# Eight-core macaron block: the dense stages cut by hidden units instead of tokens, and the threshold search spread over three engines

## The chip, the cores and the metric

The kernel runs on the 8 cores of one Trainium2 chip. Each core takes one of two batch entries of 1024 tokens (four cores repeat the work of the first layer on the same entry) and, in the last attention and the last mixture, its own quarter of heads and tokens. The metric is the device time in microseconds (us) of the slowest core, as the median of the runs shown. Engines: TensorE (PE in the rows; PEld is its weight load), VectorE (DVE), ScalarE (ACT), GpSimd (POOL), and SyncE (SP), which issues the transfers.

## What is computed

```python
x = x + 0.5 * _L0_ffn_ref(_layernorm(x))          # 8 experts, top 2, gelu
x = x + _L0_attn_ref(_layernorm(x), WQ, WK, WV, WO)   # 16 heads of 8, causal
x = x + 0.5 * _L0_ffn_ref(_layernorm(x))          # the same weights again
x = x + 0.5 * _L1_ffn_ref(_layernorm(x))          # experts: clean and perturbed
x = x + _L1_attn_ref(_layernorm(x))               # 16 heads of 64, causal
x = x + 0.5 * _L1_ffn_ref(_layernorm(x))
```

x is 2 x 1024 x 128. The first feed-forward is dense in its work: all 8 experts (128 to 512 to 128) are computed for all tokens and weighted by gates that are zero outside the top two. In the second layer the experts 1 to 7 share one perturbed copy of the weights W1, b1, W2, b2, which the kernel computes on the chip:

```python
a = jnp.abs(w); s = jnp.sort(a.ravel()); k = max(1, int(n * 0.1 / 2))
tier = jnp.where(a >= s[n - k], -1.0, jnp.where(a <= s[k - 1], 1.0, 0.0))
w_perturbed = w + 0.8 * w * tier
```

## The kernel before

The program is written by hand: each engine has its own instruction stream, and semaphores order the streams against each other. Work around the change stands in the order in which the Python code issues it.

*Stages.* They run one after the other: dense stage of the first layer, call 1; first attention; dense stage, call 2; mix 0 (the second layer's mixture, two experts, all tokens); second attention; mix 1 (two experts, the core's own 256 tokens). Each is preceded by a norm. GpSimd, VectorE and SyncE overlap parts of neighbouring stages.

*Dense stage.* `ffn_tensor`, `ffn_scalar`, `ffn_vector` and `ffn_gpsimd` loop over steps s, one expert e by one chunk c of 512 tokens, 16 steps in a call. Every fp32 product is made of three fp16 matmuls (high and low halves of both sides; helper `three`). In a step TensorE makes the hidden values of step s+1 in four PSUM banks (12 matmuls of 512 columns), and the output of step s (48 matmuls of 128 columns). ScalarE applies gelu to each bank twice, once to fp32 and once to fp16 (`h` and its high half `hH`). The low half hL = h - hH is made by VectorE for two of the four banks and by GpSimd for the other two (`POOL_LOWS`). VectorE then adds the gated output to x (four combines of 128 columns). In call 1 GpSimd also splits the weights of expert e+2 in two operations of 1024 columns (high, then low) after every second step.

*Threshold search.* The order statistics of the magnitudes are found bit by bit: 15 rounds on the upper 16 bits, one round that counts, 16 on the lower bits, 32 in all. In a round VectorE counts, for 8 thresholds (bottom and top of W1, W2, b1, b2), how many keys lie under the candidate `cand`: 8 operations with an accumulator over 512, 512, 4 and 1 keys, twice. One fp32 matmul with ones adds the counts over partitions, and in the next slot VectorE compares the total with the rank and updates `high` or `low` (`take`). Rounds 0 to 14 stand in call 1, 15 to 19 in the first attention (`COUNTS_AT`, `TOTALS_AT`), the others in call 2. `search_prepare` makes the magnitudes and the keys after call 1's first step on VectorE. When the search is over, GpSimd perturbs the weights (`perturb_gpsimd`, 28 operations), four per step from call 2's last steps on.

Of the kernel before, what the change touches and what calls it, by code (L numbers as in the profile page):

```python
# [35 lines left out]
E0 = 8  # L36
# [71 lines left out]
def build(nc, a):  # L108
    with ExitStack() as ctx:
# [51 lines left out]
        NS = 8  # L161
# [16 lines left out]
        NKEY = DFF + FC * D + 2 * FC  # L178
        key_high = sb("key_high", [P, NKEY], U16)
        key_low = sb("key_low", [P, NKEY], U16)  # L180
        key_in = sb("key_in", [P, 2 * NKEY], U16)
        miss = sb("miss", [P, 2 * NKEY], U16)
# [14 lines left out]
        load = sems("load", "x gate mix l0 a1 own")  # L197
# [24 lines left out]
        ff = carve([("h", 2 * FC * CH, F32), ("hH", 2 * FC * CH, F16), ("hL", 2 * FC * CH, F16),  # L222
                    ("u2", TOK, F32), ("hT", TOK, F32), ("t0", DFF, F32), ("t1", DFF, F32), ("t2", DFF, F32)])
        u2 = ff.u2.rearrange("p (t d) -> p t d", t=T)
        fh = ff.h.rearrange("p (s f n) -> p s f n", s=2, f=FC)
        fhH = ff.hH.rearrange("p (s f n) -> p s f n", s=2, f=FC)
        fhL = ff.hL.rearrange("p (s f n) -> p s f n", s=2, f=FC)
# [141 lines left out]
        POOL_LOWS = 2  # L369
        splits = sems("splits", "hi")  # L370

        def lows(ne):
            return FC - POOL_LOWS if ne == E0 else FC
# [13 lines left out]
        def load_halves(sp, f, e):  # L387

            if e >= WSLOTS:
                sp.wait_ge(f.y, NCH * (e - WSLOTS + 1))  # L390
            sp.dma_start(ws[:, e % WSLOTS, :, :, :].rearrange("p w h n -> p (w h n)"), kept[e]
                         ).then_inc(f.wload[e % WSLOTS], 16)
# [16 lines left out]
        def ffn_gpsimd(pool, call, f):  # L409

            def split(e):
                if e >= WSLOTS:
                    pool.wait_ge(f.y, NCH * (e - WSLOTS + 1))
                    pool.wait_ge(kept_sem[e % WSLOTS], 16 * (e // WSLOTS))
                pool.wait_ge(f.wload[e % 2], 16 * (e // 2 + 1))
                hi, lo = (ws[:, e % WSLOTS, :, j, :] for j in range(2))
                nc.gpsimd.tensor_copy(hi, wf[:, e % 2, :, :]).then_inc(splits.hi, 1)
                pool.wait_ge(splits.hi, e)
                nc.gpsimd.tensor_tensor(lo, wf[:, e % 2, :, :], hi, ALU.subtract).then_inc(f.wsplit, 1)

            if call == 0:
                split(1)
            for s in range(E0 * NCH):
                e, c = divmod(s, NCH)
                for q in range(lows(E0), FC):
                    pool.wait_ge(f.act, FC * s + q + 1)
# [1639 lines left out]
```

## Time and profile before

| | |
|---|---|
| time, median of 3 runs | 639.47 us (637.39 to 644.21) |
| profiled execution, span of its slowest core | 635.7 us; 3.8 us under the median |
| cores in that execution | 631.2 to 635.7 us |
| busy: TensorE, VectorE, ScalarE, GpSimd | 78%, 82%, 55%, 36% of the span |
| call 1 | first activations at 23.3 us, last combine starts at 149.2 us |
| call 2 | last combine starts at 464.3 us |

The span runs from the first to the last instruction of a core. Shares of busy time are means over all stages. The idle time that the rows give in brackets is that of the engine just before the row, with what ended it.

### The profile page before, as it was taken

What the parts mean: (1) busy time and instruction counts of PE and PEld (TensorE: products, weight loads), DVE (VectorE), ACT (ScalarE), POOL (GpSimd) and SP (SyncE); (2) the same over time, 40 slices, a digit from 0 to 9 for tenths busy, and PEclk for the clock granted to TensorE, in tenths of its full rate; (3) what the DMA queues carried; (4) which work ended last, traced back from release to release, by engine and by line L of the source; (5) the groups of instructions that cost most, each with busy time, mean ns of one, the idle gap of its engine ahead of it and who ended that gap; (6) DMA issues with size and microseconds to landing.
All of it is one profiled execution on the core that took longest, in us unless ns stands there. A gap on an engine that the chain in (4) does not pass through costs nothing.

```text
span 635.7 us, 11515 instructions; the slowest of 8 cores (631.2 to 635.7 us)
## 1 busy us (share of the span) xinstructions
PE 495.8 (78%) x4352; PEld 297.0 (47%) x4352; DVE 520.0 (82%) x1545; ACT 348.8 (55%) x541; POOL 228.1 (36%) x259
## 2 busy tenths in 40 slices
PE   0959798863669898999795899998837897769876
PEld 0636586542212233333243576765622673436654
DVE  4899999999659678878885799999888787678755
ACT  1739556650228354656652698587607803475936
POOL 3156545535500021222321143243597430735410
PEclk9979988996555599999989599899976987789997
DMA  6411120002030000000000011020000302222000
GB/s 151 134 66 68 67 68 35 35 2 99 4 96 1 1 1 2 1 3 1 1 2 1 1 36 34 35 68 2 1 9 10 83 1 50 51 51 51 3 2 9
DMA packets 11801, 21.13 MB, mean 33 GB/s; under 512 B 3289, under 2 KB 6114, under 8 KB 11618
## 3 DMA queue, kind: packets, MB, share of 16 engines
q1 hardware_dynamic: 11746, 20.41, 11.1%
q8 instruction: 34, 0.56, 0.4%
q14 instruction: 21, 0.17, 0.1%
HBM read 11.31 MB, written 4.33 MB: 25 GB/s over the span
## 4 chain that ended last, share of the span: by engine, by line
DVE 53%; PE 33%; ACT 7%; issue 3%; DMA 2%; POOL 2%; SPq 0%; ACTq 0%; POOLq 0%; DVEq 0%
DVE miss L1112 13%; DVE mx L984 7%; DVE arena L537 7%; PE psum L824 5%; PE psum L804 5%; DVE x L526 4%; PE psum L279 3%; PE psum L280 3%; PE psum L281 3%; PE psum L781 3%; DVE cand L1109 2%; DVE mx L1697 2%; DVE u L322 2%; ACT arena L909 2%; PE psum L337 1%
## 5 line engine op out<-in xcount | busy, mean ns | idle before, releaser
L505 ACT ACTIVATE arena<-psum,b 128x512 f32<-128x512 f32 (+1 forms) x152 | 106.0, 697 | 62.6 <-PE psum L281 62.6
L427 POOL TENSOR_TENSOR arena<-arena 128x512 f16<-128x512 f32 x64 | 76.9, 1208 | 137.9 <-ACT arena L506 137.7
L984 DVE TENSOR_REDUCE mx<-psum 128x1 f32<-128x512 f32 (+1 forms) x192 | 96.6, 552 | 30.1 <-PE psum L808 25.8
L279 PE MATMUL psum<-ws,arena 128*128 128x128 f16 x512 | 95.9, 229 | 18.4 <-DVE arena L537 15.9
L909 ACT ACTIVATE arena<-psum 128x1024 f32<-128x1024 f32 (+1 forms) x80 | 73.3, 939 | 61.3 <-PE psum L781 60.9
L506 ACT ACTIVATE arena<-psum,b 128x512 f16<-128x512 f32 (+1 forms) x152 | 106.7, 702 | 0.0
L280 PE MATMUL psum<-ws,arena 128*128 128x128 f16 x512 | 95.7, 228 | 0.0
L281 PE MATMUL psum<-ws,arena 128*128 128x128 f16 x512 | 95.6, 228 | 0.0
L943 POOL TENSOR_SCALAR_AFFINE_SELECT arena<-arena 128x256 f32<-128x256 f32 (+1 forms) x80 | 29.2, 365 | 142.6 <-ACT arena L909 142.5
L804 PE MATMUL psum<-arena 96*128 96x512 f16 (+1 forms) x192 | 65.6, 389 | 16.2 <-ACT arena L925 6.5
L537 DVE TENSOR_TENSOR arena<-arena 128x512 f16<-128x512 f32 (+1 forms) x88 | 68.1, 813 | 4.5 <-ACT arena L506 4.4
L279 PEld LDWEIGHTS psum<-ws,arena 128*128 128x128 f16 x512 | 53.2, 104 | 24.5 <-DVE arena L537 16.5
L1112 DVE TENSOR_SCALAR_CACHE_REDUCE miss<-key_in,cand 128x512 uint16<-128x512 uint16 (+2 forms) x128 | 52.7, 478 | 0.6
L280 PEld LDWEIGHTS psum<-ws,arena 128*128 128x128 f16 x512 | 52.7, 103 | 0.5
L281 PEld LDWEIGHTS psum<-ws,arena 128*128 128x128 f16 x512 | 52.8, 103 | 0.0
L337 PE MATMUL psum<-ident,u 128*128 128x128 f32 x42 | 13.0, 434 | 49.3 <-DVE u L322 49.1
L279 PE MATMUL psum<-uH,ws 128*128 128x512 f16 x128 | 50.4, 393 | 0.1
L280 PE MATMUL psum<-uH,ws 128*128 128x512 f16 x128 | 50.3, 393 | 0.0
L281 PE MATMUL psum<-uL,ws 128*128 128x512 f16 x128 | 50.2, 392 | 0.0
L1112 DVE TENSOR_SCALAR_CACHE_REDUCE miss<-key_high,cand 128x512 uint16<-128x512 uint16 (+1 forms) x120 | 49.4, 477 | 0.5
L781 PE MATMUL psum<-arena 128*128 128x512 f16 (+3 forms) x192 | 45.9, 339 | 2.7 <-ACT arena L909 2.5
L804 PEld LDWEIGHTS psum<-arena 96*128 96x128 f16 x192 | 15.7, 101 | 67.3 <-DVE mx L984 56.8
(301 smaller groups left out, 1140.6 us busy)
## 6 DMA issues: line engine op xcount, KB each, us to landing
wf<-in_W SPq DMA_DIRECT2D x8, 512.0 KB, 4.9
kept_halves<-ws SPq DMA_DIRECT2D x8, 512.0 KB, 2.9
ws<-kept_halves SPq DMA_DIRECT2D x8, 512.0 KB, 3.3
arena<-arena SPq DMA_DIRECT2D x24, 128.0 KB, 2.4
arena<-arena SPq DMA_DIRECT2D x24, 64.0 KB, 2.0
arena<-in_PJ SPq DMA_DIRECT2D x2, 512.0 KB, 5.9
x<-in_x SPq DMA_DIRECT2D x1, 512.0 KB, 8.0
arena<-mrow SPq DMA_DIRECT2D x20, 2.0 KB
```

The lines of the kernel that those rows point to most:

```text
L279: pe.matmul(out, lH, rH, start=start, stop=False, skip_group_check=skip)
L280: pe.matmul(out, lL, rH, start=False, stop=False, skip_group_check=skip)
L281: return pe.matmul(out, lH, rL, start=False, stop=stop, skip_group_check=skip)
L427: nc.gpsimd.tensor_tensor(fhL[:, s % 2, q, :], fh[:, s % 2, q, :], fhH[:, s % 2, q, :], ALU.subtract).then_inc(f.splitp, 1)
L505: nc.scalar.activation(fh[:, s % 2, q, 0:tk.width], pre, func, bias=bias)
L506: nc.scalar.activation(fhH[:, s % 2, q, 0:tk.width], pre, func, bias=bias).then_inc(f.act, 1)
L537: nc.vector.tensor_tensor(fhL[:, s % 2, q, 0:tk.width], fh[:, s % 2, q, 0:tk.width], fhH[:, s % 2, q, 0:tk.width], ALU.subtract).then_inc( ...
L781: m = nc.tensor.matmul(scores[u_ % 2][:, c:c + w_], km0[:, HG * gi + j, kt * P:(kt + 1) * P], q0[:, gi, q:q + w_], start=True, stop=True)
L804: m = nc.tensor.matmul(o_, q0[0:TERMS, gi, t * P:(t + 1) * P], km0[0:TERMS, HG * gi + j, (t - i0 - nb + 1) * P:(t - i0 + 1) * P], start=Tr ...
L909: nc.scalar.activation(p0[:, s % 2, j, 0:WIDTH[w]], scores[u_ % 2][:, 0:WIDTH[w]], ACT.Exp, scale=float(DH0) ** -0.5).then_inc(n.exp, 1)
L984: m = nc.vector.reduce_max(mx0[:, j, t, s_:s_ + 1], b[:, c_:c_ + nb * P], AX_X)
L1112: i = nc.vector.tensor_scalar(key(miss, j), key(key_high if r <= HIGH_BITS else key_in, j), against[:, j:j + 1], None, ALU.is_lt, ALU.add, ...
```

## The change

The dense stages of all four feed-forwards (both calls, mix 0, mix 1) are cut otherwise. A unit n is a quarter of an expert (128 hidden values) by all tokens of the stage: 1024, or 256 in mix 1. So a call has 32 units, a mix 8. Per unit TensorE makes 6 hidden matmuls of 512 columns in a pair of banks and 24 output matmuls, and an expert's output builds up in banks 6 and 7 over its four units; ScalarE's two activations are 1024 wide; VectorE makes the low half of the first 512 tokens and GpSimd of the other 512 (in the mixes VectorE makes all). TensorE computes two units ahead. The combines (eight of 128 columns) come once an expert, at unit 4e+5. GpSimd's weight split is cut into four operations of 512 columns, one after each unit from 2 to 25.

The search keeps 4 thresholds (bottom and top of W1 and W2) and 32 rounds, 18 in call 1 and 14 in call 2, at the units of `ROUND_UNITS`; none in the attention. In a round VectorE writes four masks of 512 in fp16 without an accumulator, TensorE adds each over the partitions with a 32-column block of ones, into four strips of bank 5, ScalarE sums the bank's rows into `tally`, VectorE spreads it to `cnt`, and the fp32 matmul with ones gives the totals. For b1 and b2 VectorE counts directly, for each of its values, how many are smaller (`count_fewer`, units 27 to 30 of call 2), from rows that two new transfers spread over the partitions (`brow`). All perturbing stands after call 2's last unit.

```diff
-        NS = 8
+        NS = 4
...
+        AHEAD_UNITS = 2
...
+            for n in range(units):
+                if n + AHEAD_UNITS < units:
+                    hidden(n + AHEAD_UNITS)
+                if search is not None:
+                    search_totals(pe, search, n + 1)
+                bias(n)
+                outputs(n)
+                if search is not None:
+                    search_sums(pe, search, n + 2)
...
+            half = tk.tiles * P if ne == E1 else POOL_HALF * CH
+            for n in range(units):
+                if n == 0 and gate[0] is not None:
+                    gate[0]()
+                for e in range(ne):
+                    if combined_at(e) == n:
+                        for c in range(tk.chunks):
+                            combine(e, c)
+                if search is not None:
+                    search_masks(dve, search, n)
+                dve.wait_ge(f.act, n + 1)
+                nc.vector.tensor_tensor(fhL[:, n % HB, 0:half], fh[:, n % HB, 0:half],
+                                        fhH[:, n % HB, 0:half], ALU.subtract).then_inc(f.split, 1)
+                if n == int(ne == E1) and gate[1] is not None:
                     gate[1]()
+                bias(n)
+                if search is not None:
+                    search_counts(dve, search, n)
+                if few and n in FEW_AT:
+                    count_fewer(dve, FEW_AT.index(n))
...
+            for n in range(E0 * FC):
+                s = slice(POOL_HALF * CH, TOK)
+                pool.wait_ge(f.act, n + 1)
+                nc.gpsimd.tensor_tensor(fhL[:, n % HB, s], fh[:, n % HB, s], fhH[:, n % HB, s],
+                                        ALU.subtract).then_inc(f.splitp, 1)
+                if call == 0 and n >= 2:
+                    e, step = divmod(n - 2, FC)
+                    if e + 2 < E0:
+                        (split_hi, split_lo)[step % 2](e + 2, step // 2)
...
-        COUNTS_AT = {51: 0, 54: 1, 61: 2, 65: 3, 69: 4, 73: 5}
-        TOTALS_AT = {53: 0, 60: 1, 64: 2, 68: 3, 72: 4}
...
+        ROUND_UNITS = [(2, 3, 4, 6, 8, 10, 11, 12, 14, 16, 18, 19, 20, 22, 24, 26, 28, 30),
+                       (2, 3, 4, 6, 8, 10, 11, 12, 14, 16, 18, 20, 22, 24)]
...
+            for j in range(NS):
+                nc.vector.tensor_scalar(mask[:, j, :], key_high[:, j % 2, :] if r <= HIGH_BITS else key_in[:, j, :],
+                                        against[:, j:j + 1], None, ALU.is_lt).then_inc(srch.mask, 1)
...
                 for j in range(NS):
+                    pe.wait_ge(srch.mask, NS * r + j + 1)
+                    i = nc.tensor.matmul(bank[5][32 * j:32 * j + 32, 0:DFF], ones16[:, :], mask[:, j, :],
+                                         start=True, stop=True)
+                i.then_inc(srch.sum, 1)
...
+                act.wait_ge(srch.sum, r + 1)
+                nc.scalar.activation(spare[:, :], bank[5][:, 0:DFF], ACT.Copy, accum_out=tally[:, 0:1]
+                                     ).then_inc(srch.tally, 1)
...
+                dve.wait_ge(srch.tally, r + 1)
+                nc.vector.tensor_scalar(cnt[:, :], ident[:, ::32], tally[:, 0:1], None, ALU.mult).then_inc(srch.cnt, 1)
...
+            for j in {0: (0,), 1: (1,), 2: (2,), 3: (3, 4)}[k]:
+                row = brow[:, 0:DFF] if j < FC else brow[:, DFF:]
+                mine_ = mb1a[:, j:j + 1] if j < FC else mb2a[:, 0:1]
+                for v, op in enumerate((ALU.is_lt, ALU.is_le)):
+                    i = nc.vector.tensor_scalar(mask[:, v + 2 * (j % 2), 0:row.shape[1]], row, mine_, None, op, ALU.add,
+                                                accum_out=fewer[:, v, j:j + 1])
...
+            at = [0 if v <= last_ else len(PERTURB) for v in range(E0 * FC + 1)]
```

VectorE in the middle of call 1, before: one step, from the split of h to the next.

```order
81 L537 TENSOR_TENSOR arena<-arena 128x512 [waits f0_act] x2
82 L526 SCALAR_TENSOR_TENSOR x<-psum,gw,x 128x128 [waits f0_x,f0_y]
83 L526 SCALAR_TENSOR_TENSOR x<-psum,gw,x 128x128 x3
84 L1088 TENSOR_TENSOR below<-psum,rank 128x8 [waits srch_tot]
85 L1089 SCALAR_TENSOR_TENSOR high<-below,high 128x8 [waits chain]
86 L1109 TENSOR_SCALAR cand<-high 128x8 [waits chain]
87 L1112 TENSOR_SCALAR miss,cnt<-key_high,cand 128x512 [waits chain]
...
93 L1112 TENSOR_SCALAR miss,cnt<-key_high,cand 128x1
94 L537 TENSOR_TENSOR arena<-arena 128x512 [waits f0_act] x2
```

VectorE at units 7 and 8 of call 1, changed: L565 is the split of h, L1162 spreads the row sum.

```order
82 L565 TENSOR_TENSOR arena<-arena 128x512 [waits f0_act]
83 L1104 TENSOR_TENSOR below<-psum,rank 128x4 [waits srch_tot]
84 L1105 SCALAR_TENSOR_TENSOR high<-below,high 128x4 [waits chain]
85 L1133 TENSOR_SCALAR cand<-high 128x4 [waits chain]
86 L1136 TENSOR_SCALAR mask<-key_high,cand 128x512 [waits chain]
87 L1136 TENSOR_SCALAR mask<-key_high,cand 128x512 x3
88 L565 TENSOR_TENSOR arena<-arena 128x512 [waits f0_act]
89 L1162 TENSOR_SCALAR cnt<-ident,tally 128x4 [waits srch_tally]
```

The counts followed the step's splits and combines and were waited for by one matmul only; the masks now stand between two splits, and counting ends with an operation behind a row sum.

TensorE in the middle of call 1, changed: L281 with 512 columns is the first of a unit's hidden matmuls, with 128 of its outputs; L1145 are the sums of the masks, L1169 the totals.

```order
174 L283 MATMUL psum<-ws,arena 128x128
175 L1145 MATMUL psum<-mask,ones 32x512 [waits srch_mask] x4
176 L281 MATMUL psum<-uH,ws 128x512 [waits f0_act]
...
182 L1169 MATMUL psum<-cnt,ones 128x4 [waits srch_cnt]
183 L281 MATMUL psum<-ws,arena 128x128 [waits f0_split]
...
195 L281 MATMUL psum<-ws,arena 128x128 [waits f0_splitp]
...
207 L281 MATMUL psum<-uH,ws 128x512 [waits f0_act,f0_wsplit]
```

Before, TensorE waited in a step for the splits, for `f.act` of the four banks and for `cnt` ahead of the outputs; it had no instruction that reads what VectorE makes for the search ahead of the next hidden matmuls. Now the sums of a round stand there.

## Rows read from the trace of the kernel before

**Rows 1.** The page's head and busy times: us, share of span, instructions.

```profile
span 635.7 us, 11515 instructions; the slowest of 8 cores (631.2 to 635.7 us)
PE 495.8 (78%) x4352; PEld 297.0 (47%) x4352; DVE 520.0 (82%) x1545; ACT 348.8 (55%) x541; POOL 228.1 (36%) x259
```

**Rows 2.** Chain that ended last, both calls: start us, us, what.

```profile
131.95 3.30 DVE miss L1112 x16
135.25 1.21 DVE arena L537 x2
...
139.07 3.30 DVE miss L1112 x16
...
149.20 1.03 DVE x L526 x4
...
439.27 3.30 DVE miss L1112 x16
...
446.27 3.30 DVE miss L1112 x16
...
464.34 1.14 DVE x L526 x4
```

**Rows 3.** Timeline of VectorE around search_prepare and call 2's gates: start, duration.

```profile
31.15 0.43 DVE L1066 TENSOR_SCALAR m1a<-m1f 128x512 int32<-128x512 int32 x1
...
40.44 1.29 DVE L537 TENSOR_TENSOR arena<-arena 128x512 f16<-128x512 f32 x2
...
367.34 2.25 DVE L537 TENSOR_TENSOR arena<-arena 128x512 f16<-128x512 f32 x2
```

**Rows 4.** Timeline of TensorE: first and last of 12 hidden, of 42 outputs.

```profile
118.11 0.38 PE L279 MATMUL psum<-uH,ws 128*128 128x512 f16 x1
...
120.48 0.38 PE L281 MATMUL psum<-uL,ws 128*128 128x512 f16 x1
...
122.67 0.22 PE L279 MATMUL psum<-ws,arena 128*128 128x128 f16 x1
...
124.96 0.22 PE L281 MATMUL psum<-ws,arena 128*128 128x128 f16 x1
```

**Rows 5.** Timeline of GpSimd and VectorE, 54 to 58 us.

```profile
54.49 2.46 POOL L419 TENSOR_TENSOR ws<-wf,ws 128x1024 f16<-128x1024 f32 x1
56.91 2.27 POOL L427 TENSOR_TENSOR arena<-arena 128x512 f16<-128x512 f32 x2
...
56.10 0.87 DVE L1089 SCALAR_TENSOR_TENSOR high<-below,high 128x8 f32<-128x8 f32 x1
57.01 1.08 DVE L1109 TENSOR_SCALAR cand<-high 128x8 f32<-128x8 f32 x1
```

**Rows 6.** Timeline of GpSimd, VectorE and TensorE, 97 to 116 us.

```profile
97.66 2.45 POOL L419 TENSOR_TENSOR ws<-wf,ws 128x1024 f16<-128x1024 f32 x1
...
97.11 3.55 DVE L537 TENSOR_TENSOR arena<-arena 128x512 f16<-128x512 f32 x2
...
100.71 0.29 PE L279 MATMUL psum<-ws,arena 128*128 128x128 f16 x1 [2.11 <-DVE arena L537]
...
115.58 0.23 PE L279 MATMUL psum<-ws,arena 128*128 128x128 f16 x1 [2.11 <-DVE arena L537]
```

**Rows 7.** Busy time by stretch: us, PE, PEld, DVE, ACT, POOL, granted clock, DMA share, GB/s.

```profile
100.00:101.00 1.00, 0.29 (x3) 0.29 (x4) 1.00 (x3) 0.78 (x2) 1.00 (x2) 0.58 0.09 37
```

**Rows 8.** Timeline of ScalarE: an fp32 1024-column exp; two gelus of 512.

```profile
119.02 0.69 ACT L505 ACTIVATE arena<-psum,b 128x512 f32<-128x512 f32 x1 [3.25 <-PE psum L281]
119.60 0.68 ACT L506 ACTIVATE arena<-psum,b 128x512 f16<-128x512 f32 x1
...
295.61 1.02 ACT L909 ACTIVATE arena<-psum 128x1024 f32<-128x1024 f32 x1 [0.33 <-PE psum L781]
```

**Rows 9.** Timeline of VectorE: the one-source u16 operation of round 16.

```profile
311.14 1.73 DVE L1095 TENSOR_SCALAR key_in<-key_high,high 128x512 uint16<-128x512 uint16 x8
```

**Rows 10.** Timeline of TensorE in the first attention: the totals of a round.

```profile
318.49 0.45 PE L1138 MATMUL psum<-cnt,ones 128*128 128x8 f32 x2 [2.20 <-DVE miss L1112]
```

More of the change, by code:

```diff
@@ L195, in build @@
         l0m = sb("l0m", [P, HG], F32)
-        load = sems("load", "x gate mix l0 a1 own")
+        load = sems("load", "x gate mix brow l0 a1 own")
         const = sems("const", "ident ones zero mask maskb identb l0 spare vone")
@@ L409, in ffn_gpsimd @@
         def ffn_gpsimd(pool, call, f):
[L411 to L419, printed above, removed]
@@ L476, in ffn_tensor @@
+                    m.then_inc(f.y, 1)
+            units = ne * FC
             hidden(0)
-            for s in range(len(order)):
-                if s == 0 and gate:
-                    gate[0]()
-                if s + 1 < len(order):
-                    hidden(s + 1)
-                if s == 0 and gate:
-                    gate[1]()
-                if search is not None and s > 1:
-                    search(s - 2)
-                bias(s)
-                outputs(s)
-            bias(len(order))
@@ L594, in outer, with at @@
                 m.then_inc(f.b2, 1)
-            def at(s):
-                for part, steps in ((gates, plan.gates), (outer, plan.outer)):
-                    for c, s_ in enumerate(steps):
-                        if s == s_:
+            def at(n):
+                for part, units in ((gates, plan.gates), (outer, plan.outer)):
+                    for c, n_ in enumerate(units):
+                        if n == n_:
                             part(c)
@@ L1044, in attn0_vector @@
             add()
-        srch = sems("srch", "cnt tot done")
+        srch = sems("srch", "mask sum tally cnt tot done few")
         HIGH_BITS, LOW_BITS = 15, 16
@@ L1132, in search_tensor, with take @@
-        def search_tensor(pe, rounds):
-            def slot(m):
-                r = rounds[0] + m
-                if r < rounds[1]:
-                    pe.wait_ge(srch.cnt, r + 1)
-                    nc.tensor.matmul(bank[5][:, 0:NS], ones[:, :], cnt[:, :], start=True, stop=True).then_inc(srch.tot, 1)
-            return slot
-        MOE_ROUNDS = E0 * NCH - 1
-        SEARCH = [(0, MOE_ROUNDS), (MOE_ROUNDS, MOE_ROUNDS + ATTN_ROUNDS), (MOE_ROUNDS + ATTN_ROUNDS, ROUNDS)]
+        def take(dve, r):
+            dve.wait_ge(srch.tot, r + 1)
+            if r == HIGH_BITS:
+                link(dve, nc.vector.tensor_tensor(rank[:, :], rank[:, :], bank[5][:, 0:NS], ALU.subtract))
+                return
+            value = high if r < HIGH_BITS else low
+            link(dve, nc.vector.tensor_tensor(below[:, :], bank[5][:, 0:NS], rank[:, :], ALU.is_le))
+            link(dve, nc.vector.scalar_tensor_tensor(out=value[:, :], in0=below[:, :], scalar=bit_of(r),
+                                                     in1=value[:, :], op0=ALU.mult, op1=ALU.add))
```

377 lines of the change are left out of this document (189 added, 188 removed).

## The prediction

> **What bounds the kernel now.** I began with the page's head: the profiled execution spans 635.7 us on its slowest core, 3.8 us under the median of 639.5 (637.4 to 644.2 over three runs), so the sum below is made in span time and its difference put on the median. VectorE is busy 82% and TensorE 78% [rows 1]. Then the chain of waits, since shares mix stages. In both calls of the first layer's dense stage the chain is almost all VectorE: sixteen counting rows (3.30 us), two splits of h (1.21), four combines (1.03), the rest of the round, and again; a step takes 139.07 - 131.95 = 7.1 us late in call 1 and 446.27 - 439.27 = 7.0 late in call 2 [rows 2]. The last combine of call 1 starts at 149.20 and of call 2 at 464.34; VectorE leaves search_prepare at 40.44 and call 2's gates at 367.34 [rows 2, 3].
>
> TensorE comes second. At full clock twelve matmuls of 512 columns start within 120.48 - 118.11 = 2.37 us, one per 0.215, and 42 of 128 columns within 124.96 - 122.67 = 2.29, one per 0.056 [rows 4], so a step (12 and 48 of them) costs 2.6 + 2.6 = 5.25 us, about 5.7 with the totals. Up to 1.4 us a step could go before TensorE binds.
>
> The third view, GpSimd's and VectorE's rows in one window, decides my forecast. At 56.10 the 8-element update of high takes 0.87 us and at 57.01 the 8-element cand 1.08; each lasts until a GpSimd operation ends (54.49 + 2.46 = 56.95; the first of the two from 56.91, at about 58.05) [rows 5]. At 97.11 two splits that need 1.21 take 3.55, with GpSimd's weight split beside them, and TensorE waits 2.11 us for the second [rows 6]. So one of the two engines stands still for the other's whole instruction, and between two dependent VectorE operations the other gets in again. The counting rows are not held: sixteen take 3.30 in every step of the chain, whatever GpSimd does. The work that the change removes is thus the work that never collides. The Trainium skill ("SBUF - State Buffer", the terms at its start) says of the port pair shared by VectorE and GpSimd that the loser fully blocks for the full instruction; the trace agrees. "VectorE: DVE Perf Modes" (Mode 4x_2P) says a 16-bit one-source operation between SBUF tiles uses both read ports; by this the new masks would be held and the old sums not.
>
> **The change, part by part.** In the new order I call "pair" a unit with a round and one without. Calls 1 and 2 have 18 and 14 rounds in 32 units; before there were 15 and 12 in 16 steps, and 5 in the first attention.
>
> *Free prices.* hidden(n): 6 x 0.215 = 1.3 us; outputs(n): 24 x 0.055 = 1.3. ScalarE's 512 columns follow at 0.58, 1024 take 1.02 in the attention's exp [rows 8], so a unit's two activations take 2.1 (bounds 2.0 and 2.3). VectorE's split 0.6; taking a total and making cand 0.6 (139.07 less 135.25 + 1.21 + 1.03 is 1.58, one hold of about 1.0 within). A mask has no row of its own. Nearest is key_in's one-source u16 operation: eight in 1.73 us, four of them of 512 [rows 9], so 0.22 to 0.43 each; I take 0.3, 1.2 for four. If unpacked, it is 0.6 like a 512-wide split. The four sums stand on different column strips; I take 0.25 us after the last mask, 0.2 to 0.9 being the bounds (one matmul, four in a row). Totals 0.4 [rows 10]. ScalarE's row sum, 0.6 by the 512-column row, lies beside hidden.
>
> *The new ring.* TensorE has sums(m) ahead of hidden(m+1), and VectorE makes masks(m) only behind split(m-1), which waits for ScalarE's unit m-1. So from activation m-1 to activation m+1 everything is in series: split 0.6, take and cand 0.6, masks 1.2, sums 0.25, hidden 1.3, activations 2.1, handovers 0.1: 6.15 us a pair. TensorE's own work is 5.25 + 0.25 + 0.4 = 5.9. Free of GpSimd, a pair would thus beat a step by 0.9.
>
> *GpSimd in the ring.* Its half of the split wakes on the same activation as VectorE's. Two take 2.27 [rows 5], one 1.14. It runs behind VectorE's 0.6 and holds the update of high: 1.14 less the 0.15 of the PSUM compare, +1.0. I see nothing to hide this: 7.15 a pair. In call 1, units 2 to 25 add a piece of the next weights behind it (the 1024-wide subtract is 2.45 with its own holds [rows 6], so 1.1 in odd units, about 0.5 for the cast in even ones), which can hold cand and a mask; and the split of unit m comes about 3.1 us after that of m-1, just as the masks start at 3.3: another 1.14. All of it gives 6.15 + 1.0 + 1.6 + 1.14 = 9.9. How much of this arrives? Before, call 1 takes 149.20 - 40.44 = 108.8 and call 2 464.34 - 367.34 = 97.0. Of the 11.8 between them three rounds explain about 5 (7.0 against 5.3, each), so some 7 of the 20 us of six weight splits got through, a third. The new order has more than twice as many VectorE operations that can be held, so I take half of the 1.6 (0.8) and a third of the 1.14 (0.4): 8.35 a pair in units 2 to 25 of call 1, bounds 7.15 and 9.9.
>
> *Rounds in neighbouring units* (three triples in call 1, two in call 2) add the way sums, row sum, cnt, totals, take, masks: about 3.7 free, 4.2 with one hold, near half a pair in call 1; in call 2 four such gaps cost 16.8.
>
> *Call 1.* The gates end at 31.15 and preparing takes to 40.44 [rows 3]. Now five absolute values (1.4, and one hold of 1.0), two copies (1.27 each as held) and memsets, 5.1 us: 36.2. The brow loads are queued with the program's first transfers, long before 31 us, and cost nothing; if they landed late, their delay would add. Split, cand, masks: first masks at 38.3. Then 12 x 8.35 = 100.2 and two pairs at 7.15 = 14.3: masks of unit 30 at 152.8. Behind them 0.25 + 1.3 + 0.4 + three outputs 4.0 = 5.95: the last combine starts at 158.8, not 149.20: +9.6.
>
> *Call 2.* From 367.2, first masks at 369.2; 16.8 and nine pairs at 7.15 = 64.4: 450.4. Behind: 0.25 + 1.3 + 0.4, nine outputs (12.0) and six hiddens (7.8), 21.75: 472.1 for 464.34: +7.8. Perturbing, now after unit 31, runs beside the norms and mix 0's first units; its 16 operations of 512 columns, at 1.1 or more, and 12 small ones end 20 to 27 us later, about when mix 0 comes to expert 1. Cost zero, up to +4 if not. The direct bias counts in units 27 to 30 are two to four each, at most 0.8 us (a quarter of 3.30), with no round beside them: hidden under TensorE's 2.6 a unit.
>
> *First attention.* Without rounds, TensorE's 2.20 us wait for a count at 318.49 goes [rows 10], with it perhaps 1 to 2 us at a lower clock behind it, as after the wait in [rows 6, 7], and five totals (0.3 each): -5, bounds -2 and -7. Next late is TensorE's own score and value work.
>
> *Mix stages.* Eight units for four steps (and for two): a shorter drain and bias sums put earlier, against one more table load in mix 1: -1.5, bounds -4 and +3.
>
> **Sum:** +9.6 + 7.8 - 5 - 1.5 = +10.9, which on 639.5 gives **650.4 us**. About 1% either way (6.4 us) is what a measurement of this kernel can tell from no change. With the bounds of the unknown prices this case alone reaches from 642 to 662.
>
> **Rivals.** (1) *Only the split holds.* The weight pieces fall on combines, which read PSUM and are not held: 7.15 in call 1 also, 12 x 1.2 = 14.4 less: 636 (628 to 642). For it: only a third got through before. Against: the update and cand follow within 0.1 us of each other, just where [rows 5] show two holds in a row. (2) *The ring runs free and TensorE binds*: GpSimd's part starts early or late enough, 6.15 a pair; 14 pairs and 11 pairs save another 25: 611 (605 to 627). For it: total work of each engine falls under the span. Against: both splits have one releaser. (3) *All four operations enter and the clock falls.* TensorE then idles 3.5 us a pair. After its 2.11 us wait the granted clock was 0.58 in the microsecond that it resumed, close to its lower level (half of 2.4 GHz); after an equal wait the first matmul at 115.58 took 0.23 us, not the 0.29 of 100.71, so it does not fall each time [rows 6, 7]. At half clock hidden costs 1.3 more, half the time 0.65: 10.55 a pair, 12 x 2.2 = 26 more: 677 (662 to 687). Unpacked masks (the change not doing what it says) end near 670 too. The point that decides is the pair in call 1: below 7.3 the kernel gets faster, above 8 slower.
>
> **Numbers.** Forecast 0.44, rival 1 0.22, rival 2 0.18, rival 3 0.16. The range 618 to 672 leaves out half of rival 2 and about half of rival 3. Faster than 633: rival 2 and half of rival 1, 0.30; within 1%: 0.22, the rest of rival 1 and the low end of the forecast; slower 0.48.
>
> **What would show it.** In the changed profile: two units of call 1 between 12 and 18 apart by 8.35 us; update of high or cand at about 1 us in nearly every round; TensorE waiting 1.5 to 3.5 us for a mask; masks of 0.3 to 0.4 us when free, over 1 when held; call 2 at 7.15 with short waits; no wait for a count in the attention. Wrong would be a GpSimd that yields, or masks that are not held.

## The result and the profile after

The changed kernel takes 697.47 us (median of four runs, 694.58 to 699.96), the kernel before 638.63 (637.39 to 644.21) in runs beside it: ratio 1.090, 95% interval 1.084 to 1.096. The forecast was 650.4, range 618 to 672. The direction was right; the time lies above the whole range. Some executions of any of these kernels are some per cent longer, with a lower granted clock on one die; the times below are of the others.

The page of the changed kernel (compare [rows 1]):

```profile
span 696.2 us, 11382 instructions; the slowest of 8 cores (688.1 to 696.2 us)
PE 536.8 (77%) x4480; PEld 303.0 (44%) x4480; DVE 478.3 (69%) x1188; ACT 354.9 (51%) x462; POOL 241.3 (35%) x274
...
PE 44%; DVE 40%; ACT 9%; issue 4%; DMA 2%; SPq 0%; POOL 0%; ACTq 0%; DVEq 0%
...
L1145 PE MATMUL psum<-mask,ones 128*32 128x512 f16 x128 | 39.4, 441 | 42.6 <-DVE mask L1136 42.4
```

VectorE has 42 us less work (478 for 520), as the change intends, and the span is 60.5 us longer. Over the whole span no engine is near its limit, and the chain changes engines all the time. The last row names the new wait: TensorE stands idle 42.4 us before its 128 mask sums, until VectorE's masks come.

Stage by stage, from the same events in both traces (core 1, span time):

| stage | before | after | difference | forecast |
|---|---|---|---|---|
| start to the last combine of call 1 | 149.2 | 187.3 | +38.1 | +9.6 |
| from there to the first split of the norm ahead of call 2's gates | 205.3 | 201.4 | -3.8 | -5 |
| from there to the last combine of call 2 | 109.9 | 130.9 | +21.0 | +7.8 |
| mix 0 | 54.1 | 54.7 | +0.6 | -1.5 with mix 1 |
| second attention | 98.0 | 98.4 | +0.4 | 0 |
| mix 1 to the end | 19.2 | 23.6 | +4.4 | |

Core 1 has the longest call 1. The mean differences over the eight cores are +35.0, -3.1, +18.8 and, for all behind call 2, +7.0.

The timeline of VectorE in call 1 (start, duration; compare [rows 5, 6, 9]) shows two rounds, units 24 and 26, every operation between them included:

```profile
140.36 0.69 DVE L565 TENSOR_TENSOR arena<-arena 128x512 f16<-128x512 f32 x1 [3.94 <-ACT arena L524]
140.97 0.15 DVE L1104 TENSOR_TENSOR below<-psum,rank 128x4 f32<-128x4 f32 x1
141.16 0.93 DVE L1105 SCALAR_TENSOR_TENSOR high<-below,high 128x4 f32<-128x4 f32 x1
142.12 1.08 DVE L1133 TENSOR_SCALAR cand<-high 128x4 f32<-128x4 f32 x1
143.24 2.39 DVE L1136 TENSOR_SCALAR mask<-key_high,cand 128x512 f16<-128x512 uint16 x4
145.55 0.68 DVE L565 TENSOR_TENSOR arena<-arena 128x512 f16<-128x512 f32 x1
147.05 0.23 DVE L1162 TENSOR_SCALAR cnt<-ident,tally 128x4 f32<-128x4 f32 x1 [0.82 <-ACT spare L1154]
149.52 2.16 DVE L548 SCALAR_TENSOR_TENSOR x<-psum,gw,x 128x128 f32<-128x128 f32 x8 [2.24 <-PE psum L283]
151.60 1.08 DVE L565 TENSOR_TENSOR arena<-arena 128x512 f16<-128x512 f32 x1
152.60 0.15 DVE L1104 TENSOR_TENSOR below<-psum,rank 128x4 f32<-128x4 f32 x1
152.78 0.93 DVE L1105 SCALAR_TENSOR_TENSOR high<-below,high 128x4 f32<-128x4 f32 x1
153.75 2.08 DVE L1136 TENSOR_SCALAR mask<-key_high,high 128x512 f16<-128x512 uint16 x4
```

Masks to masks is 10.5 us here. Four masks take 1.14 us when free (elsewhere in the same trace) and 2.39 and 2.08 here; high takes 0.93 for 0.16, cand 1.08 for 0.17, the split 1.08 for 0.69. GpSimd's timeline of the same stretch has the operations that they wait for: a half of h, a weight piece, the next half and the next piece, one behind the other without a gap:

```profile
140.41 1.66 POOL L435 TENSOR_TENSOR arena<-arena 128x512 f16<-128x512 f32 x1 [6.30 <-ACT arena L524]
142.03 1.15 POOL L423 TENSOR_TENSOR ws<-wf,ws 128x512 f16<-128x512 f32 x1
143.19 1.15 POOL L435 TENSOR_TENSOR arena<-arena 128x512 f16<-128x512 f32 x1
144.28 0.67 POOL L419 CAST ws<-wf 128x512 f16<-128x512 f32 x1
```

high ends with the first of these (142.07 and 142.09), cand with the second (143.18 and 143.20), the masks take 2.39 while the third and fourth run. The chain of waits (start, us, what; compare [rows 2]) names what the forecast's ring lacked: in every second pair it runs through TensorE's outputs and the combine of the expert before.

```profile
104.81 1.19 PE psum L1145 x4
...
107.47 0.39 PE psum L1169 x2
...
108.85 1.89 DVE x L548 x7
...
111.49 0.94 DVE high L1105
...
112.66 1.52 DVE mask L1136 x2
...
115.71 0.54 PE psum L281
116.25 0.43 PE psum L282
```

The last rows also show the clock: after its wait for the held masks of 112.66 TensorE runs 512 columns in 0.43 us, its lower level, where [rows 4] have 0.215. From 40 to 150 us the granted clock was 0.91, and 1.00 from 420 to 450 in call 2 (the next two rows; columns as in [rows 7]). The kernel before, in the third row, had 0.93 from 40 to 150, so the lower clock is mostly not new. Mix 1, last, on ScalarE's timeline: after two units the exponential of the gates and two table loads stand ahead of the other six, which then come one by one. Before, all eight pairs of 256 columns were done ahead of the gates (622.38 to 628.8) and one table load stood behind them.

```profile
40.00:150.00 110.00, 91.35 (x781) 55.65 (x778) 75.84 (x175) 57.67 (x76) 49.99 (x44) 0.91 0.13 44
420.00:450.00 30.00, 27.14 (x249) 17.25 (x247) 19.55 (x56) 20.07 (x28) 10.60 (x7) 1.00 0.07 23
```

```profile
40.00:150.00 110.00, 90.43 (x930) 67.78 (x930) 107.01 (x397) 62.34 (x106) 50.17 (x39) 0.93 0.12 44
```

ScalarE in mix 1 of the changed kernel:

```profile
682.56 1.28 ACT L1292 ACT_TABLE_LOAD   x1
683.85 0.21 ACT L1292 ACTIVATE ga<-ga 128x16 f32<-128x16 f32 x1
684.08 1.28 ACT L523 ACT_TABLE_LOAD   x1
```

### The profile page after: what moved, and what is told of

It reads as the page before. It is cut to its first block, busy times and chain, and to the rows that moved or that the text cites. A ratio compares the mean times of both kernels' runs of the same rounds, so it can differ in the third digit from the quotient of the medians.

```text
span 696.2 us, 11382 instructions; the slowest of 8 cores (688.1 to 696.2 us)
## 1 busy us (share of the span) xinstructions
PE 536.8 (77%) x4480; PEld 303.0 (44%) x4480; DVE 478.3 (69%) x1188; ACT 354.9 (51%) x462; POOL 241.3 (35%) x274
## 4 chain that ended last, share of the span: by engine, by line
PE 44%; DVE 40%; ACT 9%; issue 4%; DMA 2%; SPq 0%; POOL 0%; ACTq 0%; DVEq 0%
DVE mx L999 7%; PE psum L281 6%; PE psum L282 6%; PE psum L283 6%; PE psum L843 5%; DVE x L548 5%; PE psum L823 5%; DVE mask L1136 4%; PE psum L1145 4%; DVE arena L565 4%; PE psum L800 3%; DVE u L324 2%; ACT arena L523 2%; ACT arena L524 2%; DVE mx L1742 2%
## 5 line engine op out<-in xcount | busy, mean ns | idle before, releaser
L435 POOL TENSOR_TENSOR arena<-arena 128x512 f16<-128x512 f32 x64 | 88.7, 1386 | 200.1 <-ACT arena L524 197.0
L523 ACT ACTIVATE arena<-psum,b 128x1024 f32<-128x1024 f32 (+1 forms) x80 | 84.1, 1051 | 69.3 <-PE psum L283 69.0
L565 DVE TENSOR_TENSOR arena<-arena 128x512 f16<-128x512 f32 (+2 forms) x80 | 69.7, 872 | 50.0 <-ACT arena L524 49.6
L281 PE MATMUL psum<-ws,arena 128*128 128x128 f16 x512 | 89.2, 219 | 4.4 <-DVE arena L565 2.9
L282 PE MATMUL psum<-ws,arena 128*128 128x128 f16 x512 | 89.1, 219 | 0.0
L283 PE MATMUL psum<-ws,arena 128*128 128x128 f16 x512 | 89.0, 219 | 0.0
L524 ACT ACTIVATE arena<-psum,b 128x1024 f16<-128x1024 f32 (+1 forms) x80 | 83.5, 1044 | 0.0
L1145 PE MATMUL psum<-mask,ones 128*32 128x512 f16 x128 | 39.4, 441 | 42.6 <-DVE mask L1136 42.4
L281 PEld LDWEIGHTS psum<-ws,arena 128*128 128x128 f16 x512 | 52.7, 103 | 9.4 <-DVE arena L565 4.2
L548 DVE SCALAR_TENSOR_TENSOR x<-psum,gw,x 128x128 f32<-128x128 f32 x144 | 39.1, 343 | 24.4 <-PE psum L283 24.3
L281 PE MATMUL psum<-uH,ws 128*128 128x512 f16 x128 | 55.8, 436 | 0.0
L282 PE MATMUL psum<-uH,ws 128*128 128x512 f16 x128 | 55.2, 431 | 0.0
L282 PEld LDWEIGHTS psum<-ws,arena 128*128 128x128 f16 x512 | 50.1, 98 | 2.5
L283 PEld LDWEIGHTS psum<-ws,arena 128*128 128x128 f16 x512 | 50.1, 98 | 0.0
L1154 ACT ACTIVATE spare<-psum 128x512 f16<-128x512 f32 x32 | 19.1, 597 | 60.3 <-PE psum L1145 60.3
```

The costliest lines, as they stand in the source:

```text
L281: pe.matmul(out, lH, rH, start=start, stop=False, skip_group_check=skip)
L282: pe.matmul(out, lL, rH, start=False, stop=False, skip_group_check=skip)
L283: return pe.matmul(out, lH, rL, start=False, stop=stop, skip_group_check=skip)
L435: nc.gpsimd.tensor_tensor(fhL[:, n % HB, s], fh[:, n % HB, s], fhH[:, n % HB, s], ALU.subtract).then_inc(f.splitp, 1)
L523: nc.scalar.activation(dst, pre, func, bias=bias)
L524: nc.scalar.activation(dstH, pre, func, bias=bias).then_inc(f.act, 1)
```

## The experiments

Some of the kernels below leave work out: they show what that work costs and are no usable versions. Two explanations stood against each other at first: GpSimd's operations stop VectorE's short ones (holding), or the place of the masks in TensorE's order makes a long ring whoever holds what (placement); the clock and the units themselves were the rivals. "Pair" below is the mean of the same seven pairs of call 1 (units 8 to 10, 12 to 18, 20 to 26), from the starts of the masks on core 1; the changed kernel has 9.88.

**Less GpSimd work.** GpSimd's half of the low parts left out (8 of its 512 columns stay):

```diff
+                if n >= HB:
+                    s = slice(POOL_HALF * CH, POOL_HALF * CH + 8)
```

> The changed kernel, but from unit 3 of each call GpSimd subtracts only 8 of its 512 columns of h (its half of the low parts is left out); its weight pieces stay. Theory A (GpSimd's half holds VectorE's small updates, cand and masks): 1.2 to 1.5 us less per pair in both calls, so call 2 saves 12 to 16 us and call 1 15 to 22, and the kernel ends near 665. Theory B (the pair is long because combine, split, masks and four serial sums stand in series, the holds matter little): under 8 us in all, above 689.

Measured 662.19 (one execution), 35 us less than the changed kernel; pair 7.68. In call 2, where GpSimd has no weight pieces, the mean of the nine pairs falls from 7.75 to 7.04. So the halves cost 0.71 a pair there, where the forecast had 1.0, and the ring without them is 7.04 and not 6.15.

Weight pieces left out, for experts 3 to 7:

```diff
+                c = slice(0, DFF if e < WSLOTS else 8)
-                nc.gpsimd.tensor_copy(ws[:, e % WSLOTS, w, 0, :], wf[:, e % 2, w, :]).then_inc(splits.hi, 1)
+                nc.gpsimd.tensor_copy(ws[:, e % WSLOTS, w, 0, c], wf[:, e % 2, w, c]).then_inc(splits.hi, 1)
```

> The changed kernel, but for experts 3 to 7 of call 1 each of GpSimd's four weight pieces covers 8 columns instead of 512 (these weights are left unsplit); its half of the low parts stays. Call 2 should not change. Theory A (the pieces explain why a pair takes 9.92 us in call 1 and 7.75 in call 2): pairs of units 6 to 24 fall to 7.8 to 8.3, call 1 saves 16 to 22 us, the kernel ends near 677. Theory B (the pair of call 1 is longer for the clock, 0.91 against 1.00 in call 2, and for the DMA traffic): under 5 us less, above 692.

Measured 680.19 (ratio to before 1.066, 1.057 to 1.074), -17; pair 7.76, call 2 unchanged.

Both:

> Both edits together: GpSimd's half of the low parts is 8 columns from unit 3 of each call, and the weight pieces of experts 3 to 7 are 8 columns (those parts are left out). This is the ring without GpSimd. If the terms of the free ring were right (6.15 us a pair), call 1's pairs of units 6 to 24 and call 2's take 6.2 to 6.4 and the kernel ends near 645 (640 to 650). If a part was left out of the ring (the combine of the expert before, 2.16 us, in every second pair; the sums in series, 0.9 instead of 0.25), they take 6.8 to 7.4, call 2 saves under 10 us, and the kernel ends between 655 and 668.

Measured 652.14 (1.022, 1.014 to 1.030), -45; pair 7.18. So either kind of GpSimd work alone costs 0.5 to 0.6 us a pair over 7.18, and the two together 2.7. The rows above suggest why: together GpSimd's operations follow each other without a gap, and each VectorE operation meets the next one. The free ring is 7.18 and not 6.15. VectorE's timeline without GpSimd, a pair without a combine:

```profile
79.60 1.14 DVE L1140 TENSOR_SCALAR mask<-key_high,cand 128x512 f16<-128x512 uint16 x4
80.66 0.68 DVE L569 TENSOR_TENSOR arena<-arena 128x512 f16<-128x512 f32 x1
...
84.84 0.69 DVE L569 TENSOR_TENSOR arena<-arena 128x512 f16<-128x512 f32 x1 [2.66 <-ACT arena L528]
85.45 0.68 DVE L648 TENSOR_TENSOR x<-x,psum 128x512 f32<-128x512 f32 x1
...
86.43 0.17 DVE L1137 TENSOR_SCALAR cand<-high 128x4 f32<-128x4 f32 x1
86.64 1.14 DVE L1140 TENSOR_SCALAR mask<-key_high,cand 128x512 f16<-128x512 uint16 x4
```

7.04 us, of which 0.60 is the bias row (L648) that stands in the ring twice in a call; pairs with nothing extra take 6.44 (0.3 over the forecast's sum), pairs with a combine 6.9 to 7.4, and one 8.27. From 40 to 122 us the granted clock is 1.00 here, 0.99 and 0.98 with one kind of GpSimd work, and 0.92 with both (0.91 to 150 us). An estimate from these: a mean of 0.91 between the levels 1 and 0.5 is 18% of the pair's 9.88 us, 1.8 us, at the lower level, where the same columns take twice as long; so at most 0.9 of the 2.7 us is the clock.

**The same cut in the kernel before.**

> The kernel before with GpSimd cut as in the changed kernel's run that took 652 of 697: from step 2 of each call its low parts are 8 columns each, and the weight splits of experts 3 to 7 a few columns (those parts are left out). The prediction read a third of GpSimd's weight work as having got through in call 1 of this kernel, some 7 us. Theory A (counting rows are never held, so the old step suffers little): 6 to 16 us less, 622 to 632. Theory B (GpSimd holds the old step as much as the new pair): 35 us or more less, about 600; then the changed kernel's loss is not one of holding.

Measured 614.92 (0.959, 0.946 to 0.971), some 26 us less, more than theory A allowed and less than B. By the means over the cores call 1 loses 16 us and call 2 11.5; the changed kernel lost 33 and 10 by the same cut. So GpSimd costs both kernels the same in call 2, and the difference lies in call 1. (On cores 0 and 1 the clock was only 0.83 and 0.82 from 40 to 130 us, on the others 0.96 and 0.97; these others lose 18 us in call 1.) VectorE's groups in call 1, first of the kernel before, then without GpSimd (busy us, mean ns):

```profile
L1112 DVE TENSOR_SCALAR_CACHE_REDUCE miss<-key_high,cand 128x512 uint16<-128x512 uint16 (+1 forms) x80 | 32.9, 477 | 0.4
L537 DVE TENSOR_TENSOR arena<-arena 128x512 f16<-128x512 f32 x20 | 17.1, 893 | 0.0
...
L1109 DVE TENSOR_SCALAR cand<-high 128x8 f32<-128x8 f32 x10 | 5.3, 531 | 0.3
L1089 DVE SCALAR_TENSOR_TENSOR high<-below,high 128x8 f32<-128x8 f32 x10 | 3.6, 358 | 0.3
```

```profile
L1114 DVE TENSOR_SCALAR_CACHE_REDUCE miss<-key_high,cand 128x512 uint16<-128x512 uint16 (+1 forms) x76 | 31.3, 478 | 0.3
L539 DVE TENSOR_TENSOR arena<-arena 128x512 f16<-128x512 f32 x18 | 12.0, 707 | 0.0
...
L1091 DVE SCALAR_TENSOR_TENSOR high<-below,high 128x8 f32<-128x8 f32 x10 | 1.7, 167 | 0.3
...
L1111 DVE TENSOR_SCALAR cand<-high 128x8 f32<-128x8 f32 x9 | 1.5, 171 | 0.3
```

The counting rows have the same mean (477 and 478 ns over two widths; the 512-column ones alone 743 ns from 40 to 150 us in both) with and without GpSimd: never held. The splits, cand and high are held. Operations that read PSUM are not: a combine takes 339 ns with GpSimd and 342 without. The new masks are held: 512 ns mean for 40 masks between 76 and 154 us, against 350 without GpSimd. The Trainium skill ("VectorE: DVE Perf Modes", Mode 4x_2P) has a 16-bit one-source operation use both read ports, and the trace, where the masks are held, agrees. So GpSimd's work, with the clock that goes with it, costs the old kernel 26 us and the new one 45: about 20 of the 59 us between them. Neither trace has a wait of TensorE for GpSimd in call 1, so this is the price of what GpSimd does to VectorE.

**TensorE's order.** Sums of unit n+1 behind hidden(n+2), totals behind outputs(n):

```diff
                 if search is not None:
-                    search_totals(pe, search, n + 1)
+                    search_sums(pe, search, n + 1)
                 bias(n)
                 outputs(n)
                 if search is not None:
-                    search_sums(pe, search, n + 2)
+                    search_totals(pe, search, n + 1)
```

> The changed kernel with one edit on TensorE in the two calls: the four sums of unit n+1 stand behind hidden(n+2) and the totals behind outputs(n), instead of totals ahead of outputs(n) and the sums of unit n+2 behind them. All is still computed. Theory A (the masks stand in a ring: activation, split, take, masks, sums, next hidden, activation): with the masks out of that ring a pair of units (changed kernel: 9.92 us in call 1, 7.75 in call 2) falls to 6.5 to 7.2 us, call 1 saves 33 to 40 us and call 2 6 to 10, and the kernel ends near 655 us (645 to 665). Theory B (the stopped time is GpSimd's and VectorE's own, wherever the sums stand on TensorE): the pairs lose under 1 us, and the kernel stays above 682. Theory C (TensorE's lower clock sets the pace of call 1): no change either, above 690.

Measured 685.31 (1.074, 1.071 to 1.077), -12, nearer to theory B: pair 8.86. And without GpSimd:

> The changed kernel with TensorE's order changed (sums of unit n+1 behind hidden(n+2), totals behind outputs(n)) and without GpSimd (its half of the low parts and the weight pieces of experts 3 to 7 cut to 8 columns, those parts left out). Without GpSimd alone the pair took 6.9 to 7.1 us and the kernel 652. Theory A (that rest is still the ring, TensorE waits in it): with the masks out of the ring too, the pair falls to TensorE's own 5.9 to 6.4 us, and the kernel ends near 637 (630 to 643). Theory B (it is VectorE's and TensorE's own work, with waits for combines): no more than 4 us under 652.

Measured 637.22 (1.000, 0.999 to 1.002), -15 against the 652 without GpSimd alone; pair 6.38, TensorE's own 5.9 nearly reached. Placement is thus worth 12 to 15 us with or without GpSimd, and GpSimd's work 45 to 48 in either order; they add up. With GpSimd's work left out and the ring opened the changed kernel is even with the whole kernel before, but still 22 us above the kernel before with the same GpSimd work left out (614.92). That is about what the units cost, the next point.

**Without search.** What the units alone are worth (rounds left out of each kernel):

> The changed kernel without any search round (masks, sums, row sums, counts, totals and the updates are left out; preparing, the bias counts and perturbing stay). It shows what the units alone are worth. Theory A (the loss is all in the search's chain): a unit takes TensorE's 2.64 us or little more (up to 3.0 with the wait for a combine), call 1's last combine starts near 125 us instead of 187, call 2 saves 22 to 30 us, and the kernel ends near 610 (600 to 618). Theory B (the units themselves are slow, for GpSimd's halves and weight pieces hold the splits and the output banks wait for combines): 3.5 us or more a unit in call 1, above 630.

> The kernel before without any search round (counts, totals and updates left out everywhere, the first attention too; preparing and perturbing stay). Counterpart of the run above. From TensorE's 5.25 us a step against 7.1: call 1 loses about 20 us, call 2 12, the attention 3 to 5; near 604 (598 to 612). If it lies under the changed kernel without search, the units cost something by themselves; if above, they gain.

Measured 619.16 (0.972, 0.968 to 0.976) and 592.85 (0.931, 0.925 to 0.936). The units lose 26 us by themselves, which the forecast had at nothing. The means over cores 4 to 7 differ by +3 us to the end of call 1, +11 in call 2, +6 in mix 0 and +2.5 behind it. On core 4 both run the same 999 matmuls from the first split of call 2's norm to its last combine: 107.15 us in the units and 95.02 in the steps. TensorE is busy 97.19 and 94.13 of them, so it idles 10.0 and 0.9 us; the granted clock is 0.93 and 0.95. Most of the 12 us is thus idle time. It lies at the start (4.7 us, to 345 us of the trace), where only two units of 2.6 us are ahead while VectorE computes gate weights, at outputs that wait for both combines (1.05; each bank is used for every expert), and at the end (4.4, from 420 us on), where both chunks finish together. The rounds then cost 78 us in the units (697 - 619) and 45 in the steps (638 - 593).

**Counting rows in the units.** Four rows with a sum into cnt; no masks for TensorE, no row sum:

```diff
-                nc.vector.tensor_scalar(mask[:, j, :], key_high[:, j % 2, :] if r <= HIGH_BITS else key_in[:, j, :],
-                                        against[:, j:j + 1], None, ALU.is_lt).then_inc(srch.mask, 1)
+                i = nc.vector.tensor_scalar(mask[:, j, :].bitcast(U16), key_high[:, j % 2, :] if r <= HIGH_BITS else key_in[:, j, :],
+                                            against[:, j:j + 1], None, ALU.is_lt, ALU.add, accum_out=cnt[:, j:j + 1])
+            i.then_inc(srch.cnt, 1)
```

> The changed kernel's units, rounds and four thresholds, but each round counts by four rows of VectorE with a sum (as the kernel before does) straight into cnt: masks for TensorE, the four sums, ScalarE's row sum and the spreading multiply are gone; all is still computed. Four such rows cost 2.7 us against 1.14 for four free masks. Theory A (the mask search loses because it puts a chain VectorE, TensorE, ScalarE, VectorE, TensorE into each round and its short operations are held by GpSimd): in spite of the longer rows a pair falls from 9.9 to 6.2 to 6.9 us in call 1, call 2 loses 8 to 12 us, and the kernel ends near 648 (640 to 658), above the 625 of steps with four thresholds by what the units cost without search (25 us). Theory B (the units make any round expensive): above 670.

Measured 675.29 (1.060, 1.055 to 1.065): 22 us faster than the masks, though VectorE's four rows take 2.7 us instead of 1.14. Theory A's forecast was missed, and the time is in theory B's range (above 670): a round is expensive in the units by either way of counting. VectorE was busy 37.7 of the 40 us from 100 to 140. With the totals behind outputs(n):

> The changed kernel's units with four counting rows a round (675 us) and with the totals behind outputs(n) instead of between hidden(n+2) and outputs(n). Open: whether the 50 us by which units with counting rows lie above steps with the same rows (625) come from where TensorE waits for the count, or from the units. If from the place of the wait: outputs run while VectorE counts, 15 to 30 us less, 645 to 660. If from VectorE's own load (it is busy 94% in part of call 1) and the held splits: no more than 8 us less, above 667.

Measured 670.59 (one execution), 5 us less: VectorE's load and its held splits, not the place of the wait. VectorE was busy 39.2 of those 40 us.

**Mending the changed kernel.**

> The changed kernel mended as its trace suggests, all still computed: TensorE's order with sums behind hidden(n+2) and totals behind outputs(n); the low keys made behind unit 27, not inside unit 28's round; GpSimd's half of the low parts given to VectorE (0.6 us more a unit there), so that only the weight pieces remain on GpSimd. From the runs: 697 less 25 (half gone) less 13 (order) less 4 (low keys) plus 0 to 12 for VectorE's longer split: 655 to 667. If under 640, the mask search is worth keeping after all; theory A of the holds says it is not, since VectorE then has 1.2 us more a pair and the weight pieces still stop it.

Measured 650.28 (one execution); pair 7.95. Nothing is left out, and it is 47 us better than the changed kernel, more than was expected, and still slower than before. Moving the low keys alone:

> The changed kernel with one edit: the eight operations that make the low keys (5.3 us in the trace, at 161.9 to 167.3, between the take and the first low masks of unit 28) stand behind unit 27's split. The ring theory: unit 28's masks come 3 to 5.3 us earlier, the first call ends as much earlier, the kernel is 3 to 5 us faster (692 to 694). Rival: they only delay unit 27's cnt and the next split, and nothing is gained (697).

Measured 697.94 and 704.98: nothing gained, the rival. In its trace units 26 to 28 still take 14.0 us (13.8 in the changed kernel). Unit 27's split stands in the ring too, so the work only moved within it.

**One part alone in the kernel before.** Four searched thresholds and direct bias counts, counting rows kept:

```diff
-        NS = 8
+        NS = 4
...
+        FEW_SLOTS = {56: 0, 57: 1, 58: 2, 59: 3}
```

> The kernel before with one part of the change alone: four thresholds are searched instead of eight, still by counting rows of VectorE, and the two bias thresholds are decided from direct counts, made in the first attention behind its second round (slots 56 to 59). All is still computed. In the trace of before two small counting rows take 0.27 us together (133.29 to 133.56) and there are two such pairs a round, so a step that VectorE binds falls from 7.1 to 6.56 us: 27 rounds give 14.6 us, the bias counts take back 0 to 4 in the attention: near 625 (620 to 632). Rival: TensorE's own 5.25 to 5.7 us a step plus waits bind at once, and under 6 us are gained.

Measured 625.22, ratio 0.980 (0.977 to 0.983): 2% faster than before, as expected in size. By the means over the cores call 1 and call 2 take 6 and 13 us less, and the stretch between them 7 more (212.2 for 205.0). With three of four low parts on GpSimd (POOL_LOWS = 3):

> The version of the kernel before with four thresholds (625), with three of four low-part rows of each step on GpSimd instead of two (VectorE one). VectorE loses 0.6 us a step, which TensorE's 5.25 to 5.7 leaves room for: 28 steps give at most 16 us, 609. Against it: GpSimd then works 3.4 us a step beside weight splits of 4.9 every second step in call 1, so that its third row comes late and its operations hold VectorE's two updates more often. By the runs on holding (both kinds of GpSimd work together cost far more than each alone) I expect no gain in call 1 and at most 6 us in call 2: 618 to 632.

Measured 620.98, ratio 0.976 (0.972 to 0.980). Of the 4 us call 1 gives 2.4 by the means over the cores, against my expectation, and call 2 1.2. And the bias counts spread over the attention:

> The best version so far (steps, four thresholds, three of four low parts on GpSimd, 621), with the bias counts at slots 12, 23, 34 and 45 of the first attention instead of 56 to 59. Open: what the bias counts cost. In the attention of that version 204 to 206 us lie between the two calls against 198 before, so that they seem to cost 7 us for 6.6 us of rows. If VectorE's slack earlier in the attention takes them, 3 to 6 us less, 615 to 618; if VectorE has none there, no change (621).

Measured 620.40, 0.970 (0.956 to 0.984): no gain in time. The stretch between the calls falls by 3 us in the mean over the cores (209.9 for 212.9), but the kernel's time does not follow.

## Why the prediction was wrong, by its own steps

- **What bounds the kernel; the holding mechanism.** Right. The cut in both kernels shows it: the updates, cand, the splits and the masks are held, the counting rows never.
- **The free ring, 6.15 us a pair.** This step failed, and it is the largest miss in a pair. The ring without GpSimd is 7.18 in call 1 and 7.04 in call 2. The forecast left out of it the combine of the expert before, which stands in it every second pair, and the bias rows, once or twice a call; 0.3 is spread over the rest. At +1.0 and +0.9 a pair it makes 12 of the 19 us that the pairs of call 1 missed by, and 8 us in call 2.
- **The holds.** 2.2 us a pair were forecast in call 1 and 2.7 measured, at most 0.9 of it clock; in call 2 1.0 was forecast and 0.71 measured. The two kinds of GpSimd work were costed as separate additions; they cost 0.5 and 0.6 alone and 2.7 together.
- **The held pair of call 1.** 8.35 was forecast, 9.88 measured. The upper bound of 9.9 (all four enter) was hit by a sum with other terms, which is luck.
- **"Only a third got through before".** About right for the kernel before. Without GpSimd call 1 loses 16 to 18 us there and call 2, which has only the halves, 11.5, so an estimate from these leaves 5 to 7 us for the weight splits, against the 7 that were read. What the forecast did not see is that the halves hold the old step too. The share did not carry over to the new order: there the halved and thirded terms and the +1.0 make 2.2, and the runs 2.7.
- **The units by themselves, at nothing.** Wrong by 26 us without any round: the idle time at the start, at the banks and at the end.
- **Call 1**, +28.5 over the forecast: 12 pairs 119.1 instead of 100.2 (+18.9); units 26 to 30 22.8 instead of 14.3 (+8.5, of it 5.3 the low keys, which before were made in the attention and which the prediction left out); tail 10.8 instead of 5.95 (+4.8: the masks themselves, 2.04, were not counted, nor that both chunks finish together, 1.95); first masks at 34.7 instead of 38.3 (-3.6).
- **Call 2**, +13.2 over: nine pairs 69.8 instead of 64.4 (7.75 each for 7.15: a ring longer by 0.9, holds shorter by 0.3), gaps in the triples 18.3 for 16.8, start +0.3, tail 27.8 for 21.75: one hidden too few (1.3), the masks (1.14), the chunks (1.95), and the bias counts, which made one expert 12.6 us instead of the 10.5 that four units of TensorE take.
- **Bias counts at nothing.** Wrong by 2 us: eight rows of 0.74 and two of 0.34, with held splits of 1.68 beside them, delay a combine, and the combine delays TensorE's next expert.
- **First attention** -5: measured -3.8 (the wait of [rows 10] is gone with the rounds). Right within its bounds.
- **Mix stages** -1.5: measured +5.0 on core 1, outside the bounds. The step costed the table load and overlooked that units of 256 columns run one by one behind it.
- **The rivals.** The third (all four enter and the clock falls, 677) is nearest in time, but 697 lies above its range too. The clock was 0.91 in call 1, where the kernel before had 0.93, so it hardly fell. "No wait for a count, 42 us less on VectorE" came true without use: what VectorE lost in work it spent waiting in the ring.
- **What would show it**: masks of 0.35 us when free and up to 1.25 when held, TensorE waiting for masks (33 times, 42.4 us, the longest 6.4), high or cand at about 1 us in many rounds: all seen. The pair at 8.35 and call 2 at 7.15: not.
- **The point that decides** (above 8 us slower): right, and so the direction.

Not settled: how much of the 2.7 us is clock (the 0.9 is an upper estimate), and how the 26 us of the units divide in call 1 and the mixes. The prices of the parts (GpSimd 20, place 12 to 15, units 22 to 26) add up to about the 59 us, but each was measured with the other parts in one state or two, not in all. That a version with more banks for outputs would keep them was not tried.

## What to carry to other kernels

Cost the work of the other engine as a sequence, not as a sum: two kinds of GpSimd operation that each cost half a microsecond a pair cost 2.7 together here, where they followed each other without a gap beside a chain of short dependent operations. Replacing long operations that cannot be held by short ones that can, spread over four engines, took work off the busiest engine here and put a ring in its place; look for every operation that stands in the ring in any of its turns (the combine, the low keys, a bias row), and test by cutting the suspect out of both kernels. When a test leaves work out, set it beside the same cut in the other kernel, not beside the whole kernel. Here the useful part of the change was the plainest, four thresholds instead of eight; with it alone, and one more low part given to GpSimd, the kernel takes 621 us instead of 638.

## What the runs showed of the hardware

A counting row with a sum (512 columns of 16 bits) takes 0.74 us, one start per 0.67, and is not stopped by GpSimd; the same comparison without a sum takes 0.35 (0.27 apart) and is. Four 512-column matmuls on different column strips started 0.2 to 0.3 us apart as their masks came; one takes 0.39. In the run without GpSimd, where all four masks stood ready at 87.78, the four took 0.42 us together. At one start per 0.215 us [rows 4] they would have taken 1.0, so they ran side by side:

```profile
87.80 0.42 PE L1149 MATMUL psum<-mask,ones 128*32 128x512 f16 x4
```

GpSimd is stopped as well: its half of h took 1.15 us or 1.66, and 0.5 us more when VectorE's split started with it. The Trainium skill ("SBUF — State Buffer", the terms at its start) has the loser fully block for the full instruction; the ends at 142.07 and 142.09 agree.
